# Gated graph network with residual layer norm: a landing buffer of its own for finished states, a new order of the first two units, and another split of the last unit over the engines

**Profiler page.** The page is one execution under the profiler, slowest core; times in us unless marked ns, Lnnn a source line. Parts: engine busy times, 40 slices in busy tenths (PEclk is TensorE's granted clock), DMA queues, the critical chain, the costliest instruction groups (busy, mean ns, idle before and its releaser), DMA issues.

```text
span 941.3 us, 15054 instructions
## 1 busy us (share of the span) xinstructions
PE 914.9 (97%) x4901; PEld 783.8 (83%) x4901; DVE 791.5 (84%) x1553; ACT 524.9 (56%) x993; POOL 36.1 (4%) x45
## 2 busy tenths in 40 slices
PE   8999999999999999999999999999999999999996
PEld 6788888888888888888888888888887888888885
DVE  6788878887798878988888888888888888888988
ACT  4565555555555555555655565555655565556553
POOL 0000000000000000000000000000000000000014
PEclk9999999999999999999999999999999999999999
DMA  5221212222122221232213311133111421221211
GB/s 223 90 91 45 77 58 91 90 90 80 55 89 89 104 75 45 89 111 89 67 45 101 128 60 67 45 119 126 45 67 67 132 90 45 88 68 46 68 47 72
DMA packets 43882, 77.04 MB, mean 82 GB/s; under 512 B 4816, under 2 KB 28496, under 8 KB 43856
## 3 DMA queue, kind: packets, MB, share of 16 engines
q1 hardware_dynamic: 43856, 76.70, 24.3%
HBM read 44.05 MB, written 32.51 MB: 81 GB/s over the span
## 4 chain that ended last, share of the span: by engine, by line
PE 68%; DVE 19%; issue 5%; DMA 3%; ACT 3%; DVEq 1%; SPq 1%; POOL 0%; ACTq 0%
PE ps_r L473 10%; PE ps_r L391 8%; PE ps_r L389 8%; PE ps_r L390 8%; PE ps_v L389 6%; PE ps_v L391 5%; PE ps_v L390 5%; PE ps_agg L428 5%; PE ps_agg L434 5%; PE ps_agg L430 5%; DVE hn_rest L784 3%; DVE v L926 3%; DVE ht L937 2%; DVE x_all L967 2%; DVE rh L997 2%
## 5 line engine op out<-in xcount | busy, mean ns | idle before, releaser
L428 PE MATMUL ps_agg<-adj_head,hn_head 128*128 128x256 f32 x552 | 149.3, 293 | 9.9 <-DVE r L794 9.9
L389 PE MATMUL ps_r<-a_head,w_head 128*128 128x512 f32 x384 | 149.6, 390 | 1.6 <-DVE w_rest L784 1.6
L391 PE MATMUL ps_r<-a_head,w_rest 128*128 128x512 f32 x384 | 149.4, 389 | 0.0
L390 PE MATMUL ps_r<-a_rest,w_head 128*128 128x512 f32 x384 | 149.4, 389 | 0.0
L430 PE MATMUL ps_agg<-adj_rest,hn_head 128*128 128x256 f32 x552 | 143.2, 281 | 0.0
L688 ACT ACTIVATE z<-ps_r,bias 128x512 f32<-128x512 f32 x96 | 66.1, 690 | 119.0 <-PE ps_r L391 119.0
L428 PEld LDWEIGHTS ps_agg<-adj_head,hn_head 128*128 128x128 f32 x552 | 103.9, 188 | 27.2 <-issue 14.2
L434 PE MATMUL ps_agg<-adj_head,hn_rest 128*128 128x256 f32 x552 | 110.8, 282 | 0.0
L430 PEld LDWEIGHTS ps_agg<-adj_rest,hn_head 128*128 128x128 f32 x552 | 104.7, 190 | 3.4
L630 ACT COPY rh<-ps_agg 128x256 f32<-128x256 f32 x138 | 51.5, 373 | 67.5 <-PE ps_agg L434 66.2
L733 ACT ACTIVATE r<-ps_r,bias 128x512 f32<-128x512 f32 x96 | 66.2, 690 | 40.7 <-PE ps_r L391 40.6
(11 more groups left out here) (130 smaller groups left out, 1935.9 us busy)
## 6 DMA issues: line engine op xcount, KB each, us to landing
bounce<-h_blocks SPq DMA_DIRECT2D x46, 512.0 KB, 2.6
hn<-bounce SPq DMA_DIRECT2D x184, 128.0 KB, 3.0
x_all<-in_x SPq DMA_DIRECT2D x16, 512.0 KB, 3.9
xt<-in_x_t SPq DMA_DIRECT2D x16, 512.0 KB, 4.7
out<-x_all SPq DMA_DIRECT2D x15, 512.0 KB, 3.4
x_all<-in_w_t SPq DMA_DIRECT2D x3, 512.0 KB, 8.3
x_all<-in_adj_t SPq DMA_DIRECT2D x4, 256.0 KB, 5.3
x_all<-in_u_t SPq DMA_DIRECT2D x2, 256.0 KB, 7.9
```

Of the source, the lines that this page charges most:

```text
L389: nc.tensor.matmul(acc, lhs_head, rhs_head, start=first, stop=False, skip_group_check=joins)
L390: nc.tensor.matmul(acc, lhs_head, rhs_rest, start=False, stop=False, skip_group_check=joins)
L391: return nc.tensor.matmul(acc, lhs_rest, rhs_head, start=False, stop=last, skip_group_check=joins)
L428: nc.tensor.matmul(acc, hn_head[:, h, c, :], adj_head[:, a, c, :], start=c == 0 and not joins, stop=False, skip_group_check=joins)
```

**Starting point.**

| | before |
|---|---|
| time, median of 3 runs | 946.14 us (946.03 to 946.62) |
| profiled execution: time / span | 943.21 us / 941.3 us |
| PE busy | 914.9 us (97%) |
| DVE busy | 791.5 us (84%) |
| ACT busy | 524.9 us (56%) |
| POOL busy | 36.1 us (4%) |
| granted TensorE clock, mean | 0.998 |
| DMA moved | 77.04 MB, mean 82 GB/s |

**Task.**

```python
def ref(x, in_mat, out_mat, ...):
    h = x
    for _ in range(3):
        a_in = einsum('nm,bmd->bnd', in_mat, h)
        a_out = einsum('nm,bmd->bnd', out_mat, h)
        av = concatenate([a_in, a_out], axis=-1)
        z = sigmoid(lin(av, w3_w, w3_b) + lin(h, u3_w, u3_b))
        r = sigmoid(lin(av, w4_w, w4_b) + lin(h, u3_w, u3_b))
        hv = tanh(lin(av, w5_w, w5_b) + lin(r * h, u5_w, u5_b))
        h = (1.0 - z) * h + z * hv
    return h

x = layernorm(x + ref(x, adj, adj, ...), axis=-1)     # x: (16, 512, 256)
```

**Modification.**

- `hn_ended` is a second landing buffer. States made ready at `k_unit` 0 and 5 (the finished ones) land in it, and their residual is taken one unit later, behind the `square_rest` of `k_unit` 0 and 1. SyncE waits for the residual before (`y_ready`) before it reads blocks back into `hn_ended`.
- `h_blocks` is no buffer of its own any more; it lies in `v`, and ScalarE's tanh waits until the blocks of the unit before are stored.
- In the first two units the weight and adjacency sums, heads and rests are put in another order: ScalarE makes the head of `w5` after the z gates and that of `u5` between the r gates, and VectorE transposes the new state of the second unit before the aggregation's rests.
- In the last unit the blocks of the last but one graph go through `bounce` like all others; VectorE computes `kept` in place of GpSimd; ScalarE normalises the last but one graph and three of four chunks of the last as scale * y + offset, with the offset from GpSimd; VectorE normalises the remaining chunk.

```diff
-        h_blocks = sb("h_blocks", [P, Q, K * C * E])
         hn = sb("hn", [P, Q, QF])
+        hn_ended = sb("hn_ended", [P, Q, QF])
...
+        h_blocks = v[:, :, :].rearrange("p k n -> p (k n)").rearrange("p (j f) -> p j f", j=Q)
...
-            def send(u):
+            def send(u, landing, residuals):
                 sp.wait_ge(blocks_ready, u)
                 sp.dma_start(bounce, h_blocks[:, :, :].rearrange("p j f -> p (j f)")).then_inc(blocks_stored, 16)
                 sp.wait_ge(blocks_stored, 16 * u)
+                if residuals is not None:
+                    sp.wait_ge(y_ready, residuals)
                 for j in range(Q):
-                    sp.dma_start(hn[E * j:E * (j + 1), :, :], bounce_blocks[j]).then_inc(hn_sent, 16)
+                    sp.dma_start(landing[E * j:E * (j + 1), :, :], bounce_blocks[j]).then_inc(hn_sent, 16)
...
             def unit(i, k_unit, first_pair=False, last_pair=False):
-                final = last_pair and k_unit == UNITS - 1
-                if not (first_pair and k_unit == 0):
-                    (send_last if final else send)(UNITS * i + k_unit)
+                if k_unit == 0:
+                    if not first_pair:
+                        send(UNITS * i + k_unit, hn_ended, 2 * i - 1)
+                elif k_unit == UNITS - 1:
+                    send(UNITS * i + k_unit, hn_ended, None if first_pair else 2 * i)
+                else:
+                    send(UNITS * i + k_unit, hn, None)
...
         @block.gpsimd
...
-            for k in range(K):
-                nc.gpsimd.tensor_tensor(kept[:, k, :], xt[:, 1, k, :], ht[:, 1, k, :], ALU.add).then_inc(last_sum_ready, 1)
-            for k in range(K):
-                pool.wait_ge(z_ready, 2 * LAST + k + 1)
-                nc.gpsimd.tensor_tensor(zh[:, k, :], z[:, k, :], ht[:, 1, k, :], ALU.mult).then_inc(zh_ready, 1)
...
-                nc.gpsimd.tensor_tensor(kept[:, k, :], kept[:, k, :], zh[:, k, :], ALU.subtract).then_inc(kept_ready, 1)
...
+            nc.gpsimd.tensor_tensor(offset[:, 0, :], less_mean[:, 0, :], rstd[:, 0, :], ALU.mult).then_inc(offset_ready, 1)
...
         @block.scalar
             def candidate(u):
+                if not (isinstance(u, int) and u == 1):
+                    act.wait_ge(blocks_stored, 16 * (u - 1))
                 for o in range(K):
                     act.wait_ge(v_done, 2 * u - 1 + o)
...
                 if isinstance(u, int) and u < PLAIN:
+                    if not very_first:
+                        sums_head(0)
                     aggregation_head(u, 0)
...
                     aggregation_head(u, 1)
                     if very_first:
-                        for w in ("w3", "w4", "w5"):
-                            weight_head(w)
+                        weight_head("w3")
+                        weight_head("w4")
+                    else:
+                        sums_head(1)
...
                 for o in range(K):
                     gate(u, o)
+                if very_first:
+                    weight_head("w5")
                 for o in range(K):
...
+                    if o == 0 and very_first:
+                        weight_head("u5")
...
+            act.wait_ge(offset_ready, 1)
+            for c in range(C):
+                nodes = rows(PAIRS - 1, 0).rearrange("p (f c e) -> p f c e", c=C, e=E)[:, :, c, :]
+                last = nc.scalar.activation(nodes, nodes, ACT.Identity, bias=offset[:, 0, c:c + 1],
+                                            scale=rstd[:, 0, c:c + 1])
+            last.then_inc(out_ready, 1)
+            act.wait_ge(offset_ready, 2)
+            for c in range(CH):
+                last = last_scaled(c)
+            last.then_inc(out_ready, 1)
+            act.wait_ge(offset_ready, 3)
+            last_scaled(C - 1).then_inc(last_half_ready, 1)
...
         @block.vector
-            def transpose_blocks(u, parity):
+            def transpose_blocks(u, parity, ended_before=False):
+                if ended_before:
+                    hn_moved(u - 1)
                 dve.wait_ge(h_ready, 2 * u)
...
             def finish(u, h):
-                dve.wait_ge(blocks_ready, LAST)
-                for q, j in LAST_MOVED:
-                    last = nc.vector.tensor_copy(*block_move(q, j))
-                last.then_inc(hn_moved_last, 1)
-                residual(u, PAIRS - 1, 0)
+                dve.wait_ge(xt_landed[1], 16 * PAIRS)
+                for k in range(K):
+                    nc.vector.tensor_tensor(kept[:, k, :], xt[:, 1, k, :], ht[:, 1, k, :], ALU.add
+                                            ).then_inc(last_sum_ready, 1)
...
+                reset_state(u, 0, h)
+                residual(u, PAIRS - 1, 0, hn_ended)
+                reset_state(u, 1, h)
+                for k in range(K):
+                    reset_rest(u, k)
                 dve.wait_ge(y_ready, B - 1)
-                for k in range(K):
-                    statistics(PAIRS - 1, 0, range(CH * k, CH * (k + 1)))
-                    reset_state(u, k, h)
-                reset_rest(u, 0)
+                statistics(PAIRS - 1, 0)
...
             def unit(i, k_unit, last_pair=False):
...
+                elif isinstance(u, int) and u < PLAIN:
+                    split_x_t(0, 1)
+                    transpose_blocks(u, other)
+                    aggregation_rest(u, 0)
+                    aggregation_rest(u, 1)
+                    second_adjacency_sums()
                 else:
-                    transpose_blocks(u, other)
+                    transpose_blocks(u, other, ended_before=k_unit < 2)
...
-                if measured:
-                    dve.wait_ge(y_ready, 2 * i - 1 + k_unit // 2)
+                if k_unit < 2 and not first_pair:
+                    residual(u - 1, i - 1, k_unit, hn_ended)
...
                 if very_first:
                     weight_sum("w4")
                     weight_difference()
+                    weight_sum("w5")
                     weight_rest("w4")
-                    weight_sum("w5")
+                    first_adjacency_sums()
                     weight_rest("w5")
-                    adjacency_sums()
-                    for k in range(K):
-                        reset_state(u, k, h)
+                    reset_state(u, 0, h)
+                    weight_rest("u5")
+                    reset_state(u, 1, h)
                     for k in range(K):
                         reset_rest(u, k)
-                    weight_rest("u5")
                     x_head(pair, other)
                     x_rest(pair, other)
-                    split_x_t(pair, other)
                     return
...
-                if ended:
-                    residual(u, i if k_unit else i - 1, other)
```

More of the change, by code:

```diff
@@ L132, in gated_graph_resnorm @@
         rstd = sb("rstd", [P, 2, C])
+        less_mean = sb("less_mean", [P, 2, C])
+        offset = sb("offset", [P, 2, C])
         zero = sb("zero", [P, 1])
@@ L182, in gated_graph_resnorm @@
         hn_sent = sem("hn_sent")
-        hn_copied = sem("hn_copied")
         blocks_stored = sem("blocks_stored")
@@ L190, in gated_graph_resnorm @@
         out_ready = sem("out_ready")
-        hn_moved_last = sem("hn_moved_last")
         last_sum_ready = sem("last_sum_ready")
@@ L194, in gated_graph_resnorm @@
         kept_ready = sem("kept_ready")
+        mean_negated = sem("mean_negated")
+        offset_ready = sem("offset_ready")
+        last_half_ready = sem("last_half_ready")
         vz_ready = sem("vz_ready")
@@ L205, in gated_graph_resnorm @@
         LAST = UNITS * PAIRS - 1
[L206 to L213, removed]
         def half_cols(half):
@@ L241, in rows @@
             return x_all[:, bass.ds(2 * pair + parity, 1), :].rearrange("p b f -> p (b f)")
+        quarter = [[adj_raw[:, CH * m:CH * (m + 1), half_cols(n)] for m in range(HALVES)] for n in range(HALVES)]
         moved_rows = hn[:, :, :].rearrange("p q f -> p (q f)")
@@ L287, in send @@
                 sp.wait_ge(blocks_stored, 16 * u)
+                if residuals is not None:
+                    sp.wait_ge(y_ready, residuals)
                 for j in range(Q):
-                    sp.dma_start(hn[E * j:E * (j + 1), :, :], bounce_blocks[j]).then_inc(hn_sent, 16)
[L291 to L295, removed]
-            def unit(i, k_unit, first_pair=False, last_pair=False):
-                final = last_pair and k_unit == UNITS - 1
-                if not (first_pair and k_unit == 0):
-                    (send_last if final else send)(UNITS * i + k_unit)
+                    sp.dma_start(landing[E * j:E * (j + 1), :, :], bounce_blocks[j]).then_inc(hn_sent, 16)
+            def unit(i, k_unit, first_pair=False, last_pair=False):
+                if k_unit == 0:
[5 more added lines that the diff above has]
+                    send(UNITS * i + k_unit, hn, None)
                 if k_unit in (1, 2) and not last_pair:
@@ L331, in _ @@
                 part = slice(half * CH * D, (half + 1) * CH * D)
```

(107 more changed lines are left out.)

**Forecast.** TensorE, busy 97% of the span, was taken as the bound, so its waits counted: 9.9 + 4.2 + 2.2 = 16.3 us, and 946.1 - 16.3 = 929.8 us, in a range of 926.5 to 934.0.

**After the run.** Run time went down by 2.5%.

The changed kernel takes 922.55 us (median of 4 runs, 921.53 to 923.16), the kernel before 946.09 us (944.53 to 946.62): a ratio of 0.9753, 95% interval 0.9736 to 0.977, or 23.5 us less. The forecast was 929.8 us, 16.3 us less, in a range of 926.5 to 934.0: the way was right, the size too small.

A forecast was written before the change was run, and what follows sets the result against it.

The forecast's parts named there:

- The main cause: Pairs 1 to 7: moving the residual behind the square rests removes TensorE's 14 waits for VectorE's square sums, 9.9 us.
- The start: First two units: reordering removes TensorE's waits for a weight's rest and a reset head; 4.3 us, counted as 4.2.
- The end: Last unit: the 1.6 us reset-rest wait and sharing the last chunks, about 0.5 us, less an added offset; counted 2.2.
- The ways to a slower time: Tanh waiting for blocks' store, 0.4 us in 47 units (948.6 us); smaller, residual delaying second unit's reset state; slower: 0.03.

**Why the prediction was right in direction and too small in size.**

**The main cause.** The forecast said that two units in each of seven pairs are delayed because the residual of a finished state, 1.22 us, stands ahead of the next unit's new state on VectorE, and that the change frees them. That is right and is most of the gain: with the residual alone put back into its old place the changed kernel took 939.26 us instead of 922.55, 16.7 us of the 23.5, and TensorE's 14 waits for the square sums came back. The mean granted clock was 0.998 in both traces.

**The step that failed is the size of this term.** It was put at 9.9 us, the sum of those waits as the profile lists them, "the whole 9.9 us". It is worth 15 us by the traces (seven pairs of 114.66 us that became 112.53) and 16.7 us by putting the residual back; of the 1.7 us between the two, 0.9 are delayed units that were longer still with the residual put back (pairs of 114.8 us), and 0.7 lie in the first two pairs, which were disturbed more. A listed wait begins only where the modelled end of the last matmul is past, and a matmul of 512 columns is drawn 0.39 us long while the next one normally starts 0.23 us after it. TensorE's timeline in the second unit of a pair before:

```profile
150.61 0.40 PE L473 MATMUL ps_r<-ht_head,u_head 128*128 128x512 f32 x1
150.93 0.39 PE L428 MATMUL ps_agg<-adj_head,hn_head 128*128 128x256 f32 x1
151.15 0.28 PE L430 MATMUL ps_agg<-adj_rest,hn_head 128*128 128x256 f32 x1
...
151.98 0.40 PE L473 MATMUL ps_r<-ht_head,u_rest 128*128 128x512 f32 x1
153.00 0.38 PE L428 MATMUL ps_agg<-adj_head,hn_head 128*128 128x256 f32 x1 [0.62 <-DVE r L794]
153.21 0.28 PE L430 MATMUL ps_agg<-adj_rest,hn_head 128*128 128x256 f32 x1
```

and the same six matmuls after the change:

```profile
145.46 0.39 PE L471 MATMUL ps_r<-ht_head,u_head 128*128 128x512 f32 x1
145.68 0.28 PE L426 MATMUL ps_agg<-adj_head,hn_head 128*128 128x256 f32 x1
145.80 0.28 PE L428 MATMUL ps_agg<-adj_rest,hn_head 128*128 128x256 f32 x1
...
146.63 0.40 PE L471 MATMUL ps_r<-ht_head,u_rest 128*128 128x512 f32 x1
146.87 0.29 PE L426 MATMUL ps_agg<-adj_head,hn_head 128*128 128x256 f32 x1
146.99 0.28 PE L428 MATMUL ps_agg<-adj_rest,hn_head 128*128 128x256 f32 x1
```

Read from start to start, the last wait costs 1.02 - 0.24 = 0.78 us, not 0.62; the first matmul behind it holds the engine 0.21 us instead of 0.12; and an earlier product of the same unit, which has no wait listed at all, loses 0.10 us before it and 0.10 behind its first matmul. Together that is 1.07 us. It was to be seen before the change: a unit that holds a residual had a period of 19.88 or 19.82 us, an ordinary one 18.75.

The Trainium skill, "Perfetto Trace Analysis", section Identifying the Most-Contended Engine, says that the busy share of matmuls is not a good measure of the distance to the limit, because pipelined matmuls look smaller in the trace, and names the matmul work done against the peak and the busy share of the weight loads instead. The traces agree that it is a poor measure, here because the records cover lost time: with the same 4901 matmuls the matmuls' busy time fell from 914.9 to 910.3 us, so 4.6 us of lost time had been counted as busy, while the weight loads' stayed 783.8 us and their share rose from 83% to 85%.

**The start** was put at 4.2 us, from the listed waits of 1.6, 0.8 and 1.9 us; the kernel before with only the new order of its first two units took 941.19 us against 946.0, 4.8 us less. The mechanism held: the wait for the weight's rest and the one of issue (time in which the engine waits for nothing that the profile shows) are gone, and 0.4 us is left on the reset heads of 2.1. The size was read too small in the same way as the main term: from start to start, less the usual 0.23 us, the three waits cost 1.75, 0.98 and 2.05 us, 4.8 together.

**The end** was put at 2.2 us; the kernel before with only the new last unit took 943.41 us against 946.0, 2.6 us less (1.0 to 3.0). The wait of 1.6 us for the last reset rest is gone, and the last residual takes 1.22 us instead of the 2.20 that it took while GpSimd worked beside it. That the sum came so near is in part luck. Its parts, a wait of 1.6 us and about 0.5 for sharing the last chunks less an added offset, make at most 2.1 us. In the traces the path from the last matmul of adjacency head and node head to the first tanh of the last unit shrank by 2.1 us (13.65 to 11.53), more than the listed 1.6; the step behind that tanh shrank by 0.3, as VectorE no longer normalises the last but one graph there; and sharing the last chunks gave 0.1, not 0.5: from the end of GpSimd's last `rstd` to the end of the last chunk it is 1.02 us before and 0.94 after, since ScalarE starts its 0.57 us only behind the offset.

**The sum.** 16.7 for the residual, 4.8 for the start and 2.6 for the end make 24.1 us, against 23.5 measured at once; the three hardly interact. With the first term at 16.7 and the other two as forecast (4.2 and 2.2) the sum would have been 23.1 us and the time 923.0 us.

**The ways to a slower time** did not come about. The blocks now lie in the buffer that the tanh writes, so the tanh could have waited for their store in each of 47 units: the changed kernel's list of ScalarE's waits shows the tanh waiting for TensorE's products alone, 31.7 us in 48 waits, as in the kernel before (31.0 us in 47):

```profile
ACT v L619 <- PE ps_v L389: 31.7, 48, 1.1
```

The residual in the second unit of a pair could have delayed that unit's reset state: VectorE still idles 0.66 us for the landing of the nodes there, so it did not.

**The range** of the forecast ended at 926.5 us, since it was laid around a sum whose largest term had only its listed size as evidence.

**What to carry to other kernels.**

Size a repeated wait by the period of the units with and without it, read from the starts of one instruction that occurs once in each, not by the idle time that the profile lists: here the listed 9.9 us were worth 15 to 16.7. On an engine that runs in program order, an instruction that nothing waits for soon belongs behind the ones that feed the busiest engine, and here a second landing buffer kept the next landing from waiting for it (the move without the buffer was not tried): the moved residual still takes 1.22 us, and costs nothing where the engine idles for a transfer anyway. Before a gain of a few us is read from two traces, see whether the traces are of typical executions, by their time and by their granted clock.

**What the runs showed that was not expected.**

Executions of the kernel before differ by up to 4.4 us (943.21 us for the first trace, 947.63 us for the second) while their undisturbed pairs are equal to 0.06 us: the first pair takes 114.61 us in one and 116.82 us in the other. About half of these 2.2 us is the granted clock, which was 0.50 from 50 to 53 us in the second trace and 1.00 in the first, behind a wait of TensorE of 1.9 us that both have; the other half is one store of the blocks that took 4.10 us instead of 3.07. Why the clock fell in one and not in the other, and what delays that store, was not tried.

VectorE's residual took 2.20 us with GpSimd at work on tensors of its own and 1.22 us without. The Trainium skill, "SBUF — State Buffer", section SBUF: two separate sides, says that VectorE and GpSimd share one pair of ports, which one of the two locks for a whole instruction when VectorE has two inputs in SBUF and GpSimd reads SBUF too. The trace agrees in that the slow instructions have two such inputs and run beside GpSimd's, while the statistics between them, with one input, are not slowed (0.75 us for two beside GpSimd, 1.40 us for four without it); that the lock is the reason was not tested by itself.
